# A diffusion block in float32: work and waits moved across four stage boundaries, with shared tiles

**Profiler page.** One profiled execution on the slowest core, in us unless ns is written; L12 is line 12 of the kernel. 1 busy time (PEld: TensorE's weight loads), 2 busy tenths in 40 slices (PEclk: granted clock), 3 DMA queues, 4 the chain that ended last, 5 costly groups with the idle time before them and its releaser, 6 DMA issues. The chain is left out here.

```text
span 2316.9 us, 34979 instructions
## 1 busy us (share of the span) xinstructions
PE 2179.6 (94%) x13356; PEld 1450.3 (63%) x13356; DVE 1558.2 (67%) x1760; ACT 1122.2 (48%) x1155; POOL 1712.3 (74%) x771
## 2 busy tenths in 40 slices
PE   6699999999999999999999999997886999697998
PEld 4455555555555555555555555553885888597887
DVE  3578888778776676666666666672685999596322
ACT  3255555555554444444454445444343565354544
POOL 3388888888998889888988898898346999343111
PEclk9899999999999999999999999998998999898999
DMA  4312212122211121112111211112543555440000
GB/s 155 123 51 66 86 65 83 51 70 72 80 55 47 65 74 65 55 56 83 61 50 65 74 65 56 56 38 96 191 143 123 178 170 175 178 170 29 23 23 27
DMA packets 127801, 196.57 MB, mean 85 GB/s; under 512 B 36848, under 2 KB 91888, under 8 KB 123312
## 3 DMA queue, kind: packets, MB, share of 16 engines
q1 hardware_dynamic: 127664, 194.71, 25.0%
HBM read 95.57 MB, written 47.71 MB: 62 GB/s over the span
## 5 line engine op out<-in xcount | busy, mean ns | idle before, releaser
L1243 POOL TENSOR_TENSOR sums<-sums,probs 128x1024 f32<-128x1024 f32 x384 | 995.4, 2592 | 166.7 <-ACT probs L965 143.5
L1084 DVE TENSOR_REDUCE maxima<-tops 128x2 f32<-128x1024 f32 x505 | 618.9, 1225 | 413.9 <-PE tops L901 411.0
L965 ACT ACTIVATE probs<-scores 128x2048 f32<-128x2048 f32 x256 | 480.5, 1877 | 490.6 <-PE scores L922 467.0
L936 PE MATMUL o_ps<-probs,v_tokens 128*64 128x512 f32 x2048 | 492.5, 602 | 0.0
L936 PEld LDWEIGHTS o_ps<-probs,v_tokens 128*64 128x64 f32 x2048 | 129.9, 136 | 249.2 <-issue 248.7
L901 PE MATMUL tops<-k_hi,q_hi 64*128 64x512 f32 x1010 | 227.5, 447 | 6.4 <-DVE maxima L1084 6.3
L918 PE MATMUL scores<-q_hi,k_hi 64*128 64x512 f32 x1024 | 202.7, 391 | 1.8 <-DVE maxima L1084 1.3
L918 PE MATMUL scores<-q_hi,k_lo 64*128 64x512 f32 x1024 | 202.6, 391 | 0.0
L918 PE MATMUL scores<-q_lo,k_hi 64*128 64x512 f32 x1024 | 201.7, 390 | 0.0
L1221 POOL TENSOR_TENSOR rows_area<-rows_area,first_sin 128x1024 f32<-128x1024 f32 x64 | 181.5, 2837 | 21.6 <-DMA rows_area<-rows_area 21.6
L1238 POOL TENSOR_TENSOR sums<-probs 128x1024 f32<-128x1024 f32 x64 | 156.8, 2450 | 8.8 <-ACT probs L965 8.8
(11 more groups left out here) (213 smaller groups left out, 4714.4 us busy)
## 6 DMA issues: line engine op xcount, KB each, us to landing
rows_area<-rows_area SPq DMA_DIRECT2D x196, 256.0 KB, 2.4
divisor<-inv_d SPq DMA_DIRECT2D x64, 256.0 KB, 3.9
rows_area<-o_self SPq DMA_DIRECT2D x16, 1024.0 KB, 4.9
o_cross<-rows_area SPq DMA_DIRECT2D x32, 512.0 KB, 3.3
rows_area<-o_cross SPq DMA_DIRECT2D x16, 1024.0 KB, 4.8
o_self<-o_raw SPq DMA_DIRECT2D x16, 512.0 KB, 2.9
o_self<-o_last SPq DMA_DIRECT2D x16, 512.0 KB, 2.9
wqk_hi<-wqk_split SPq DMA_DIRECT2D x24, 256.0 KB, 2.9
```

Of the source, the lines that this page charges most:

```text
L936: mm = nc.tensor.matmul(o_ps[head[h]], tokens[:, 2 * kp + j, dims], probs[s % 2][:, j, h], start=(s % 4 == 0 and j == 0), stop=(s % 4 == 3 ...
L965: nc.scalar.activation(probs[s % 2][:], scores[:], ACT.Exp, scale=SCALE).then_inc(s_exp.sem, 1)
L1084: nc.vector.tensor_reduce(maxima[:, qt // 4, j, :, qt % 4:qt % 4 + 1], scan_bank(p, n), AX.X, ALU.max) \
L1243: nc.gpsimd.tensor_tensor(sums[hf][:], sums[hf][:], probs[s % 2][:, j], ALU.add) \
```

**Timings so far.**

- median of 3 runs: 2312.92 us
- profiled execution, its own time: 2318.66 us
- its span: 2316.9 us
- TensorE busy: 2179.6 us, 94%
- VectorE busy: 1558.2 us, 67%
- ScalarE busy: 1122.2 us, 48%
- GpSimd busy: 1712.3 us, 74%

**Reference program.**

```python
# x (4, 1024, 256), cond (4, 256), ctx (4, 64, 192); 16 heads of 64
attn_in  = adaln(x, cond, ln1, g1, b1)
x = attn(attn_in, attn_in, sa_wq, sa_wkv, sa_wo, sa_bo) + x
cross_in = adaln(x, cond, ln1, g1, b1)
x = attn(cross_in, layernorm(ctx), ca_wq, ca_wkv, ca_wo, ca_bo) + x
ffn_in   = adaln(x, cond, ln2, g2, b2)
x = gelu(ffn_in @ ff_w1 + ff_b1) @ ff_w2 + ff_b2 + x
# attn: q, k, v by matmul, rope on q and k, softmax(q k^T / 8) v, then @ wo + bo
```

**Modification.** The context's stores are no longer awaited at the end of the start stage: ScalarE waits for them ahead of its first evacuation in self-attention. The last pair's last two adds, the ones-matmuls of its second half and their copy move from self-attention into po. The cross-attention's two tables and its first weight are loaded in po, by the queue that loads po's rows. The first feed-forward weight is split in the last group of pc. Tiles are shared between stages so that these have room.

```diff
 # start: stores, and who waits for them
+                store_k(0)
+                store_v(0)
+                store_k(1)
+                store_v(1)
-                for n in range(2):
-                    ...
-                sp.wait_ge(s_store, 64)
 # self-attention
                 def rows(i, p):
                     after(act, s_proj, p, i + 1)
+                    if p == 0 and i == 0:
+                        act.wait_ge(keep.s_ctx, 64)
...
-                        if s == 2 and real(t - 1):
+                        if s == 2 and finished(t - 1):
                             sum_rows(t - 1, 1)
...
-                    else:
+                    elif i == 0 or finished(p):
                         after(pe, s_acc, p, added[4 * i + 3])
...
-                        if real(t):
+                        if real(t) and (finished(t) or s < STEPS - 1):
                             add(t, s)
 # projection: queue
                 if first:
                     last, pair = keep.last, PAIRS - 1
+                    loads(0)
+                    after_sp(sp, last.s_copied, pair, 2, keep.s_carrier)
                     sp.dma_start(last.sums, keep.divisor[0:P:DH]).then_inc(last.s_sums.sem, 16)
-                    loads(0)
...
                 if next_weights:
+                    sp.wait_ge(s_w_lo, 1)
                     next_weights.load(sp)
 # projection: GpSimd, first instructions
+                if first:
+                    last, pair = keep.last, PAIRS - 1
+                    after(pool, last.s_exps, pair, STEPS)
+                    for j in range(2):
+                        after(pool, last.s_adds, pair, last.steps_added[STEPS - 2] + j)
+                        nc.gpsimd.tensor_tensor(keep.last_sums[:], keep.last_sums[:], keep.last_probs[:, j], ALU.add) \
+                          .then_inc(last.s_adds.sem, 1)
                 pool.wait_ge(s_w, weights.total)
 # projection: ScalarE
                 halves(0, 1)
+                if first:
+                    after(act, keep.last.s_sum_rows, PAIRS - 1, 2)
+                    nc.scalar.activation(keep.divisor[:, HALF:N], last_ps[:], ACT.Copy).then_inc(keep.last.s_copied.sem, 1)
                 halves(1, 0)
...
+                if split:
+                    after(act, s_mm, GROUPS - 1, 1)
+                    act.wait_ge(next_weights.loaded, next_weights.total)
+                    nc.scalar.activation(split.hi, next_weights.tile["w1_raw"][:], ACT.Copy).then_inc(split.s_hi, 1)
                 act_modulate(nc, act, ln, keep, m, GROUPS - 2)
 # projection: TensorE, first instructions
+                if first:
+                    after(pe, keep.last.s_adds, PAIRS - 1, keep.last.steps_added[STEPS - 1])
+                    for h in range(2):
+                        mm = nc.tensor.matmul(last_ps[h * DH:(h + 1) * DH], keep.ones[:], keep.last_sums[:, h], start=True,
+                                              stop=True)
+                    mm.then_inc(keep.last.s_sum_rows.sem, 1)
 # projection: VectorE, last group
                 new_rows(last, 0)
+                if split:
+                    dve.wait_ge(split.s_hi, 1)
+                    for k in range(KD):
+                        nc.vector.tensor_tensor(split.lo[k], next_weights.tile["w1_raw"][:, k], as_f32(split.hi[:, k]),
+                                                ALU.subtract).then_inc(split.s_lo, 1)
                 new_rows(last, 1)
 # cross-attention
+def cross_weights(keep, sb, sem, io):
+    place = {"ca_cos": keep.area[:, 0], "ca_sin": keep.area[:, 1],
+             "ca_w_raw": keep.last_sums[:, 0, 0:KD * P].rearrange("p (k n) -> p k n", k=KD)}
+    return Weights(lambda n, s, d: place[n] if n in place else sb(n, s, d), sem, "ca", {
+        "cos": ([P, N], io["cos"]), "sin": ([P, N], io["sin"]), "w_raw": ([P, KD, P], io["w_cross"][0])})
-                weights(0)
-                for dst, src in ((cos[:], io["cos"]), (sin[:], io["sin"])):
-                    sp.dma_start(dst, src).then_inc(s_in, 16)
...
-                dve.wait_ge(s_in, 32)
+                dve.wait_ge(ahead.loaded, ahead.total)
                 low_w(0)
 # feed-forward
-                nc.scalar.activation(w1_hi[:], w1_raw[:], ACT.Copy).then_inc(s_w_hi, 1)
                 nc.scalar.activation(w2_hi[:], w2_raw[:], ACT.Copy).then_inc(s_w_hi, 1)
...
-                pe.wait_ge(s_w_hi, 1)
-                pe.wait_ge(s_w_lo, 1)
+                pe.wait_ge(split.s_hi, 1)
+                pe.wait_ge(split.s_lo, KD)
                 group(0, first=True)
```

More of the change, by code:

```diff
@@ L270, in phase_start @@
         w_raw = sb("cx_w_raw", [P, 2, KD * 2 * HALF], F32)
-        w_hi = sb("cx_w_hi", [P, 2, KD * 2 * HALF], F32R)
-        w_lo = sb("cx_w_lo", [P, 2, KD * 2 * HALF], F32R)
+        w_hi = [sb(f"cx_w_hi{n}", [P, KD * 2 * HALF], F32R) for n in range(2)]
+        w_lo = [keep.wide_hi, keep.wide_lo]
         cos, sin = ahead.tile["cos"], ahead.tile["sin"]
         z, z_swap = (keep.area[:, n:n + 2].rearrange("p a (h b m) -> p (a h) b m", b=B, m=M) for n in (0, 2))
-        v = sb("cx_v", [P, HP, B, 2, M], F32R)
+        v = keep.ctx_v
         c_turned = ps("cx_turned", [P, 2, ct * P], F32)
@@ L282, in phase_start @@
         s_swap = [sem(f"cx_swap{n}") for n in range(2)]
-        s_store = sem("cx_store")
+        s_store = keep.s_ctx
         s_whi, s_wlo, s_k, s_v, s_evac, s_sin, s_cos, s_sum = (
@@ L295, in v_target @@
         def v_target(i, par, h, f):
-            return v[h * DH:(h + 1) * DH, half(i // 2), 2 * (i % 2) + par, f]
+            return v[i // 2][h * DH:(h + 1) * DH, :, 2 * (i % 2) + par, f]
         with nc.Block() as block:
@@ L324, in _, with store_k, store_v @@
                 swap(1)
-                for n in range(2):
-                    pairs = slice(n * hr * B, (n + 1) * hr * B)
+                pairs = [slice(n * hr * B, (n + 1) * hr * B) for n in range(2)]
+                def store_k(n):
+                    sp.wait_ge(s_sum, n + 1)
+                    sp.dma_start(k_dram[pairs[n]].rearrange("(h b) p n -> p h b n", b=B), z[:, half(n)]).then_inc(s_store, 16)
+                def store_v(n):
                     sp.wait_ge(s_vhi.sem, 8 * (n + 1))
                     sp.wait_ge(s_vlo.sem, 8 * (n + 1))
[L329 to L332, removed]
-                sp.wait_ge(s_store, 64)
+                    sp.dma_start(v_dram[pairs[n]].rearrange("(h b) p n -> p h b n", b=B),
+                                 as_f32(v[n]).rearrange("p h b f n -> p h b (f n)")).then_inc(s_store, 16)
+                store_k(0)
+                store_v(0)
+                store_k(1)
+                store_v(1)
             @block.gpsimd
@@ L402, in cols @@
                     first = ((2 * k + z) * hr + r) * P
-                    return w[0:kw[k], n, first:first + count * P]
+                    return w[n][0:kw[k], first:first + count * P]
                 products = [(a, b, k) for k in range(2) for a, b in split_products(w_hi, w_lo, c_hi, c_lo)]
@@ L460, in high_weights @@
                     act.wait_ge(s_w[n], 16)
-                    nc.scalar.activation(w_hi[:, n], w_raw[:, n], ACT.Copy).then_inc(s_whi, 1)
+                    nc.scalar.activation(w_hi[n][:], w_raw[:, n], ACT.Copy).then_inc(s_whi, 1)
                 def keys(n):
@@ L549, in low_weights @@
                     dve.wait_ge(s_whi, n + 1)
-                    nc.vector.tensor_tensor(w_lo[:, n], w_raw[:, n], as_f32(w_hi[:, n]), ALU.subtract) \
+                    nc.vector.tensor_tensor(w_lo[n][:], w_raw[:, n], as_f32(w_hi[n][:]), ALU.subtract) \
                       .then_inc(s_wlo, 1)
@@ L601, in phase_self_attention @@
         z_rot = [keep.area[:, 4 + n] for n in range(2)]
-        q_hi = [sb(f"q_hi{u}", [P, N], F32R) for u in range(2)]
-        q_lo = [sb(f"q_lo{u}", [P, N], F32R) for u in range(2)]
+        q_hi, q_lo = ([wide[:, u * N:(u + 1) * N] for u in range(2)] for wide in (keep.wide_hi, keep.wide_lo))
         k_hi = [sb(f"k_hi{u}", [P, N], F32R) for u in range(2)]
@@ L611, in phase_self_attention @@
         fold = sb("fold_ones", [P, P], F32R)
-        probs = [sb(f"probs{i}", [P, 2, 2, HALF], F32) for i in range(2)]
-        sums = [sb(f"sums{hf}", [P, 2, HALF], F32) for hf in range(2)]
+        probs = [sb("probs0", [P, 2, 2, HALF], F32), keep.last_probs]
+        sums = [sb("sums0", [P, 2, HALF], F32), keep.last_sums]
         o_raw = [sb("o_raw0", [P, N], F32), keep.o_last]
         divisor, compact = keep.divisor, keep.compact
-        ones = sb("ones", [P, DH], F32)
+        ones = keep.ones
         scores = ps("scores", [P, 2, 2, HALF], F32)
@@ L1269, in phase_self_attention @@
                                                                           s_store)
+            s_exps, s_adds, s_sum_rows, s_copied = s_exp, s_acc, s_sum, s_sread
+            steps_added = added
         keep.last = Last
@@ L1276, in project_weights, with phase_project @@
                                    "bias": ([P, D], io[bias].partition_broadcast(P))})
```

(82 more changed lines are left out.)

4 lines of the change are left out of this document (2 added, 2 removed).

**Forecast.** TensorE was taken as busy 94% of the span, idling at four stage boundaries; savings of 7.0 + 7.1 + 5.8 + 4.4 = 24.3 us, less about 0.8, gave 2289.5 us, range 2284 to 2297.

**Effect.** Run time went down by 0.67%.

The changed kernel takes 2299.14 us (2295.61 to 2303.15, 5 runs) beside 2312.92 us (2311.94 to 2314.89, 5 runs): ratio 0.9933, 95% interval 0.9917 to 0.9948, that is 13.8 us faster, 12 to 19 by the interval. The forecast was 2289.5 us, 2284 to 2297.

What follows compares the result with a forecast made beforehand.

Steps and rivals of the forecast that it cites:

- 24.3 us of savings: At the four stage boundaries: savings of 7.0, 7.1, 5.8 and 4.4 us, summed.
- 0.8 us for contention and the stores: Taken off the sum for GpSimd and VectorE slowing each other in po and for the stores: about 0.8 us.
- what shortens a boundary shifts all that follows, so here the savings add: At four boundaries where TensorE idles at a barrier: each saving moves everything later forward, so they sum to 24.3 us.
- the start's 7.0 us: Context to self-attention: without awaiting the stores the stage begins near 56.8 instead of 63.98 us, about 7.0 us saved.
- the first projections go to four separate banks, so I count about 7.0 us saved: Start of self-attention: ScalarE's first evacuation now waits for the stores, yet about 7.0 us are still counted as saved.
- 4.7 us instead of 7.1: Self-attention to po: with last adds, ones-matmuls and copy moved into po, the barrier opens at about 1606.6, saving 7.1 us.
- the two adds (some 4.9 us) then run beside the splitting: In po: GpSimd's two adds, some 4.9 us, run beside the splitting of po's weights and first rows, which takes longer.
- 5.8 forecast: Po to cross-attention: with tables and weight in place TensorE starts near 1744.8 instead of 1750.59, saving 5.8 us.
- 4.4: Pc to feed-forward: TensorE's wait for the first weight's split, from 2117.48 to 2122.07, shrinks by 4.4 us.
- The split of the feed-forward's weight went into idle time, as forecast: Last pc group: the split moves into idle stretches of ScalarE and VectorE, with the tail hardly later; 4.4 us saved.

Runs made afterwards that it cites:

- a second one: The changed kernel with nothing altered, run again on another chip against the kernel before: 2299.18 us, ratio 0.9922 (0.9906 to 0.9938).
- the second trace of before: The kernel before with nothing altered, run again for the trace of another execution: 2316.03 us, ratio 0.9998 (0.9986 to 1.0010).

**Why the forecast had the direction right and the size wrong.**

**Measured.** The kernel became faster, 2312.92 to 2299.14 us, because all four boundaries became shorter: in the means of two traces of either kernel the stretches that hold them shrank by 6.9, 4.7, 7.5 and 3.7 us, 22.7 in all. The forecast added up 24.3 us of savings, each counted up to TensorE's first instruction behind its boundary, took off 0.8 us for contention and the stores (2312.92 less 23.5 is 2289.4; it wrote 2289.5), and held that "what shortens a boundary shifts all that follows, so here the savings add". That is the step that failed: 6.2 us were given back inside self-attention, 3.7 up to its first pair's output and 2.4 in its later pairs, and 0.4 in the feed-forward. What remains is 16.1 us in the traces, 7.4 less than the forecast's 23.5; the times show 13.8 in the first comparison and 17.9 in a second one.

**The largest part of the shortfall: the start's 7.0 us.** Up to TensorE's first product of self-attention the saving came as forecast, from 65.48 to 58.90 us. ScalarE, which now waits for the stores, lost nothing by it: its first evacuation begins 2.9 us after that product, as before. What failed is that the step "the first projections go to four separate banks, so I count about 7.0 us saved" looked only at who waits for the stores, not at what they delay on the way. The context's last store, 1 MB, is issued at 56.61 us and lands 5.1 us later. Meanwhile self-attention's queue issues its first weight stores and asks for its mask; counted from the first product, the mask lands 1.5 us later than in the kernel before, the first exchange of rows 1.3. From the first product to the first pair's stored output 143.9 to 144.8 us pass in three traces instead of 140.3 to 141.1, and TensorE's granted clock, averaged from 15 to 65 us after that product, is 0.71 to 0.74 instead of 0.80 to 0.85. With the last store issued only after the first two pairs' exchanges that stretch took 140.7 us at a clock of 0.84, and the kernel 2294.24 us, 22.4 below the kernel before on the same chip. With the stores awaited again and all else as changed it took 2300.05 us, beside 2299.18 for the changed kernel on the same chip: the removed wait was worth about 1 us, not clear of nothing.

Three things limit this, so that the store in flight is the likely cause and not the only one shown. The deferred store was traced once, and its gain in the times, 22.4 against 17.9 us on another chip, is within the intervals. One trace with awaited stores took 143.2 us at a clock of 0.76; there TensorE's first products took 0.63 us each, instead of 0.39, for 5.7 us and not for 2.3 to 3.6 as elsewhere, so a late transfer is not the only thing that prolongs the stretch. And the stores also have a new order: the first pair's output was stored at 206.5 us in both traces of the kernel before, at 203.4 and 207.0 in two with awaited stores in the new order, and at 202.2 to 203.8 in three without the wait. What is left of the start's saving there can thus come from the order as well as from the wait.

**The price of the shared tiles, put at nothing in the forecast.** Each later pair of self-attention takes 46.9 us with the tiles in their new places and 46.8 without, in six traces against two; over self-attention that is 2.4 us. The projections' matmuls take 447, 395 and 393 to 394 ns instead of 444, 392 and 391. It was there also with all four moves undone and the tiles alone kept (with the new order of the stores and a later load of pc's next weights). Which of the moved tiles does it, and how, was not tried.

**The boundary to po: 4.7 us instead of 7.1.** The barrier does open 7.2 us sooner after the last evacuation, but "the two adds (some 4.9 us) then run beside the splitting" was the step that failed: they ran in turn with it. GpSimd's two adds took 2.35 and 4.28 us, VectorE's two subtractions between and after them 2.64 and 4.43 instead of 2.29 each; the second began at 1609.77, while the second add lasted until 1612.05, and ended at 1614.20, 2.15 us after it. From the start of the first add to the end of the last subtraction 8.86 us passed, close to the 9.3 that the four take alone (2.36 for an add, 2.29 for a subtraction). The Trainium skill, "SBUF — State Buffer", section "SBUF: two separate sides", says that a GpSimd operation that reads SBUF and a VectorE operation with two SBUF inputs lock each other out for a whole instruction; the trace agrees, with the 8.86 us of the four in turn. TensorE, which needs that subtraction and first has the ones-matmuls to do (they ended at 1614.07), reached its first product 10.1 instead of 14.8 us after the last evacuation began. With the sums put back into self-attention the subtraction took 2.29 us again, and those 10.1 us were 14.8. The forecast had named the contention, but took off only 0.8 us for it and the stores together, where the boundary alone lost 2.4.

**Right: cross-attention and feed-forward.** From the start of the last subtraction to cross-attention's first product 7.84 us became 2.09 (7.02 in the second trace of before), 4.9 to 5.75 us against 5.8 forecast. At the feed-forward 5.64 became 1.35, 4.3 against 4.4. The split of the feed-forward's weight went into idle time, as forecast: the two sums of the last group between which VectorE now does its part of it begin 3.01 us apart, 3.12 before. Po itself became some 2 us shorter up to its last subtraction, which the forecast did not have and whose cause was not looked for; that was luck, and without it the measured time would have been still further off.

**What stays open.** Medians of the kernel before differ by 4 us between sessions (2312.92, 2317.04 and 2316.68), and the stretch from cross-attention to the feed-forward lasted 364.2 to 368.8 us with the same code in it. The intervals of the ratios reach some 3 to 4 us to either side, so the share that each part has in the 13.8 us is known from the traces and not from the times; putting the sums back cost 1.9 us by the median and 4.7 by the trace of the boundary.

**What to carry to other kernels.**

- A wait that is taken away leaves its transfer in flight: ask which loads of the next stage it will share the queue with, and what waits for those loads. If the data is needed late, issue the store late.
- Work moved to an idle engine is priced with what runs beside it there; between GpSimd and VectorE the durations from a quiet stretch don't hold.
- Count a saving at the boundary and again at the first steady milestone of the next stage, and compare steady iterations of both traces: a tenth of a microsecond a pair was visible there and not in the medians.

**What the runs showed of the hardware that was not expected.**

- The same matmul with the same operands' shapes took 3 ns more of 392 with the tiles in other places (six traces against two); why is not known.
- The issue of the second weight store of self-attention by the queue took 1.19 us with the context's store in flight (three traces) and 0.42 to 0.43 with it awaited or deferred (five).
- Two adds of GpSimd and two subtractions of VectorE, started beside each other, ran in turn: 8.86 us for the four, and the one that came second was lengthened by what was left of the other (an add of 2.36 us to 4.28, a subtraction of 2.29 to 4.43).
- A transfer left in flight at the start of a stage went with a lower granted clock of TensorE long after it had landed: from 15 to 65 us after the stage's first product the mean was 0.71 to 0.74 with the store in flight and 0.84 with it deferred, and in the first ten of these microseconds 0.50 with 14 matmuls against 0.70 with 22. One trace with awaited stores, in which TensorE itself started slowly, had 0.76. The Trainium skill, "TensorE: Matmul & The Clock Gate", section "What's actually happening", has two levels, 1.2 and 2.4 GHz, which the engine's activity decides; 0.50 is the lower one all through, 0.70 a mixture.
